# Idle matrix products in an early stage of a two-layer transformer kernel, and a new static order on five engines

### What does this kernel compute?

```python
x = x + attn_a(layernorm(x))   # 32 query heads, 8 key heads, head size 16, rope, causal softmax, dense 512x512 + bias
x = x + ffn(layernorm(x))
x = x + attn_b(layernorm(x))   # the same shapes, other weights and scale, no bias
x = x + ffn(layernorm(x))      # the same weights as the first ffn

def ffn(x):
    result = x @ W_base.T + b_base                       # 512 -> 512
    ax     = x @ A_w.T                                   # rank 16
    probs  = softmax(x @ router_w.T)                     # 8 experts
    mixed  = einsum('bseq,bse->bsq', einsum('bsr,erq->bseq', ax, cores), probs)
    return result + (mixed @ B_w.T) * 2.0
```

### Which lines change?

Three things. First, in the very first product by weights (`QKV` of tile 0, first half) five idle products on zeros (512 columns, fp32) are issued ahead of the wait for the second pair of weight pieces. Second, ahead of each of the eight `nat` steps of tile 0 two idle products are issued (512 columns, bf16, of the constant `sel_sb`); they write to a bank of the turned scores and take no part in the result. Third, the orders of all five queues are rewritten. No other instruction is added or removed.

The diff:

```diff
--- before.py
+++ after.py
@@ -68,7 +68,7 @@
 SCORE_BANKS, WORK_BANKS = 3, 4
 
 
-WARM_START, WARM_SECOND = 15, 7
+WARM_START, WARM_SECOND, WARM_CHUNK, WARM_SCORES = 15, 7, 5, 2
 QRING = 2
 
 
@@ -245,20 +245,20 @@
 
 ORDER = {
     "tensor": spelled("tensor",
-        "cdcdwdgdhghhhhihghchjjhjihjhdcdkghjjhjihjhdgjhkhjjhijjgjhkhjhjjjhhkhojoijhjjhjhjhkkhgjjjhdjhjjhkhjjjhijjhjhkkh"
-        "jjjhjhjojhjojjjigkkhjjhjhkjhrjjjhsjjohjokkjjjuhrjjjhsjjivkkjjrjjJjuvjjjJkkjjCjsjjjCjjDkkoudoDvJGrdsgCvuGJDghhh"
-        "ChdhiDGhdhjGhjghjihjjhhkhjjjhjhjjkhjjgjihhjjkkhjjhjhjjjhjkjjjhkhjjoijjjojkjjjkjjjjkjjjjjjkjjjkkroosvurJsvuJ"),
+        "cddcwdgdghhhhghihhhchjdjihjhdjhcjgjikhjhjgjjhdgjhkjhjhijjjhhkkhjjhjjhjjhoojijhhkkhjjhjjhjgjjhdjhkhjjhjihjhkkhj"
+        "jgjhjoojhjjhjkhhjjjihjhrkkjjhjjhjhjjshjrjojkkjjojhsjijjuvkkjjrujjJjjvjjJkkjjjsjjjjjCCkkDodouvJdgrGDsvuCJGDhhhh"
+        "CgdhihDhGdgGhjjhjhjijhhjjhjkhjjhjhjkgjjihhjjkkhjjhjjhjjhjjhjokjhjjoijkjjjkjjjkjrjjjkjjjsjjjkjjjkkuoovJrsvuJ"),
     "vector": spelled("vector",
-        "abIaIbcIIddecfedafedhahbhhhfehbhchhhhfdcedlhhhefhdfhhhlehhhhhhlfohhphhhlhdhhhqhhehhhhhfolphqhhhrlhshtohrhpsqtl"
-        "rJAJBABCsDCtEldFoepqfJArDBsdeEtFCfJABhhhChDEhFdeDEhFhfdhehhhhhhfhhlhhhhlhhhhoplqlnropsqtrJstJ"),
+        "abcIaIbIIddecfedafedhhfhehbahhhhcfhbdhhedhcefhhflhdhehhlhhhhhhlofphhhhhlhdhhhehqhfhlhohhhhhhrphhqhslhtrohpsqtl"
+        "JABJArBsClDCtEdoeFpfJqArdBDsEteFJCAfhBhhhDCEhdhFeDhEfFdhehhhhfhhhhlhhhhhhlhhopqlrstlnopqrJstJ"),
     "scalar": spelled("scalar",
-        "bcIIIbIcffgIgfIibgcjjibjjfwcgfjjijfnjgjjijjgjjjjjnIfjjIijjjnjjgjjnjjjjjjijjjjfIjjjjjjjjIigjjIjjqnjjrjqjjjjnsjj"
-        "jujjrjjjijqjsjjrujjIjjjBjjnBjjjjCjsjDCFnudfDqrGdBsgFCufGDgBCdFiDGFdfGgjjijjjjjfjjjjjgijjjjIIjjjjjjjnjjnjjjijjj"
-        "jjjjjjjjjjjjqjjjnjjrnsqursu"),
+        "bcIIIIbcffggfIgiwbfcijjbjIfjcgifjjjgjnjjgjjjifjjjIjjjjjnjIijjjjjjgjnjIjjjjijjfjgnjjjjqjjnjjjijjrjjjjIjqjjIjnjs"
+        "jjrjjiIsjujjqjjjjjujjjBnrjjjBjjjjjCCsnDFduIfqdgrGDBsufFCGDBCgFdiDfGFdgGjjjjijjfjjjjjjgijjjjIjjjjjjnjjnjjjijjjj"
+        "jqjjjjjjjrjjjjnjjsjjjnuqrsu"),
     "gpsimd": spelled("gpsimd",
-        "aaddddaaIddnIednepnIdIeenIIpnnqpqIAAqIDnndpDqAdADdDdInInpqnpq"),
+        "aaddddaIaddedIInennpdnIIqpnqnIepeIqAAInDndpAdqDIADdDdInnpnqpq"),
     "sync": spelled("sync",
-        "HHiHiiHiiHiHHiHiJiHHiJiJJiJJ"),
+        "HHiiHiiHHiiHiHHiHJJHiJiiiJJJ"),
 }
 
 UNITS = [unit for step in ORDER["tensor"] for unit in units_of(step)]
@@ -908,7 +908,8 @@
                 pieces = range(KT_HID)[pieces]
                 for k in pieces:
                     if unit in FIRST_PRODUCTS and k % 2 == 0:
-
+                        if unit == FIRST_PRODUCTS[0] and k:
+                            keep_warm(WARM_CHUNK, *zeros)
                         wait_split(pe, 2 * unit[2] + k // 2)
                     nc.tensor.matmul(dst, turned[0][:, k, columns], weights[0][:, k, first:first + width],
                                      start=(opens and k == pieces[0]), stop=False)
@@ -1046,6 +1047,8 @@
                 elif kind == "nat":
                     if at == [0, 0, 0, 0]:
                         pe.wait_ge(masks_loaded, 16 * 5)
+                    if at[0] == 0:
+                        keep_warm(WARM_SCORES, sel_sb[:], sel_sb[:].unsqueeze(1).to_broadcast([P, BANK // P, P]))
                     natural(*at)
                 elif kind == "MT":
                     turn_max(*at)
```

### What does the profiler show before the change?

The page is one execution under the profiler, slowest core; times in us unless marked ns, Lnnn a source line. Parts: engine busy times, 40 slices in busy tenths (PEclk is TensorE's granted clock), DMA queues, the critical chain, the costliest instruction groups (busy, mean ns, idle before and its releaser), DMA issues.

```text
span 223.5 us, 4018 instructions; the slowest of 8 cores (221.2 to 223.5 us)
## 1 busy us (share of the span) xinstructions
PE 211.4 (95%) x1310; PEld 149.8 (67%) x1310; DVE 163.8 (73%) x486; ACT 141.3 (63%) x299; POOL 86.1 (39%) x135
## 2 busy tenths in 40 slices
PE   6879879999999999999999999999999999999983
PEld 5657767957566765757576676998785664635871
DVE  2285985899999999989672917677979999432852
ACT  2542776567788568698375893477476797496220
POOL 3733590225530779151308282561320056103020
PEclk9979976999999999999999999999999999999998
DMA  5987303000300012220000000000051010000011
GB/s 105 288 257 156 128 1 99 3 3 3 100 3 3 15 56 75 70 73 0 3 0 3 23 3 0 0 4 0 0 166 53 0 51 1 1 0 3 0 47 47
DMA packets 7539, 10.30 MB, mean 46 GB/s; under 512 B 2176, under 2 KB 4304, under 8 KB 7520
## 3 DMA queue, kind: packets, MB, share of 16 engines
q1 hardware_dynamic: 7520, 10.06, 15.5%
HBM read 8.91 MB, written 0.52 MB: 42 GB/s over the span
## 4 chain that ended last, share of the span: by engine, by line
PE 72%; DVE 9%; DMA 8%; ACT 3%; POOL 3%; issue 2%; SPq 1%; DVEq 0%; ACTq 0%
PE scores L997 13%; PE work L967 12%; PE ctx_ps L1016 12%; PE work L913 8%; PE work L919 7%; PE work L915 7%; PE work L896 6%; PE scores L1002 5%; DMA stage<-in_wd 4%; DMA x_sb<-in_x 4%; PE work L1095 1%; DVE rowmax L1228 1%; ACT QT L660 1%; POOL w_lo L616 1%; DVE stats L1141 1%
## 5 line engine op out<-in xcount | busy, mean ns | idle before, releaser
L769 ACT ACTIVATE probs<-scores 128x512 f32<-128x512 f32 (+1 forms) x128 | 67.0, 571 | 20.8 <-PE scores L997 11.2
L997 PE MATMUL scores<-QT,KT 128*128 128x512 f32 (+1 forms) x128 | 48.4, 438 | 0.0
L967 PE MATMUL work<-KT,QT 128*128 128x384 f32 (+11 forms) x144 | 44.9, 390 | 1.4 <-ACT QT L660 0.7
L1224 DVE CUSTOM_DVE_ANT_0 work<-work,seen_sb 128x288 f32<-128x288 f32 (+7 forms) x64 | 34.9, 601 | 2.4 <-PE work L967 2.3
L967 PEld LDWEIGHTS work<-KT,QT 128*128 128x128 f32 x144 | 25.8, 196 | 14.6 <-issue 7.1
L1016 PE MATMUL ctx_ps<-probs,V 128*32 128x512 f32 (+1 forms) x256 | 30.5, 574 | 0.0
L997 PEld LDWEIGHTS scores<-QT,KT 128*128 128x128 f32 x128 | 23.6, 193 | 10.0 <-ACT probs L769 3.4
L557 POOL TENSOR_TENSOR rstd<-veps,neghalf 128x1 f32<-128x1 f32 x14 | 8.3, 595 | 44.0 <-DVE veps L1143 37.6
L580 POOL TENSOR_TENSOR rot<-qk,sin_sb 128x160 f32<-128x160 f32 (+1 forms) x24 | 13.6, 588 | 27.3 <-DVE qk L1167 19.5
L913 PE MATMUL work<-w_hi,xT_hi 128*128 128x384 f32 (+1 forms) x64 | 20.6, 338 | 2.3 <-DVE w_lo L1359 2.1
L1228 DVE TENSOR_REDUCE rowmax<-work 128x2 f32<-128x128 f32 (+7 forms) x48 | 19.8, 462 | 3.0 <-PE work L976 3.0
(11 more groups left out here) (130 smaller groups left out, 437.2 us busy)
## 6 DMA issues: line engine op xcount, KB each, us to landing
stage<-in_w SPq DMA_DIRECT2D x6, 384.0 KB, 3.2
stage<-in_wd SPq DMA_DIRECT2D x4, 512.0 KB, 7.8
stage<-in_wf SPq DMA_DIRECT2D x2, 536.0 KB, 3.5
x_sb<-in_x SPq DMA_DIRECT2D x4, 256.0 KB, 6.7
probs<-in_w SPq DMA_DIRECT2D x2, 384.0 KB, 7.6
x_own<-x_sb SPq DMA_DIRECT2D x4, 128.0 KB, 2.6
b_sb<-in_b SPq DMA_DIRECT2D x2, 192.0 KB, 7.9
QT<-minus_max SPq DMA_DIRECT2D x24, 4.0 KB
```

Source lines behind the costliest of these rows:

```text
L769: nc.scalar.activation(probs[:, s % RING, lo:hi], scores[:, s % SCORE_BANKS, lo:hi], ACT.Exp).then_inc(exp_done, 1)
L967: ins = nc.tensor.matmul(bank(unit)[:, 0:len(gs) * keys], QT[:, n % QRING, q, j * P:(j + 1) * P], KT[:, layer, gs[0]:gs[-1] + 1, 0:keys], ...
L997: ins = nc.tensor.matmul(scores[:, s % SCORE_BANKS, lo:hi], KT[:, layer, g, i * P:(i + 1) * P], QT[:, n % QRING, g // 2, lo:hi], start=Tru ...
L1224: drained(nc.vector.tensor_tensor_reduce(bank(unit)[:, 0:keys], bank(unit)[:, 0:keys], seen[:, BANK - keys:BANK], 1.0, MASKED, ALU.add, AL ...
```

### How long did it take before?

| quantity | us |
|---|---|
| time before, median of 3 executions | 228.25 |
| lowest and highest of the three | 227.17, 228.4 |
| the profiled execution, its own time | 225.69 |
| span of its slowest core (core 6) | 223.5 |
| spans of the 8 cores | 221.2 to 223.5 |
| TensorE busy in the span of core 6 | 211.4 (95%) |
| VectorE, ScalarE, GpSimd busy | 163.8, 141.3, 86.1 |

### What was predicted before the run?

TensorE is busy without a gap from about 38 us, so the stretch before it decides. Gains of 3.15, 1.97 and 0.3 less costs of 3.7 and 0.5 give -1.2 us; from 228.25, with a little for later stages, 226.8 us (224.5 to 229.3).

### Did it help?

The edit saved 0.56% of the run time.

| | before | after |
|---|---|---|
| median of 20 executions, us | 227.63 | 225.76 |
| ratio after to before, 95% interval | | 0.9944 (0.9921 to 0.9967) |
| the profiled execution, us | 225.69 | 226.66 |
| span of its slowest core, us | 223.5 | 224.5 |
| TensorE busy in that span, us | 211.4 | 211.9 |

The kernel is 0.56% faster, about 1.3 us. The medians are over all executions; the ratio leaves out those in a slower state, in which one die shows a lower granted clock or the time is over 1.5% above the fastest. The two profiled executions alone would say the opposite: that of before was one of its shortest, and in that of after two cores (3 and 6) got their last weight pieces late. So what follows compares stages by equal work, or many executions.

The account below looks back on a forecast made before the run.

Parts of the forecast that it names:

- Idle products keep the clock up from 31 to 38 us: TensorE, 31 to 38 us, granted clock 0.55: if idle products hold the clock, 0.45 x 7.00 = 3.15 us comes back.
- The gaps of 26 to 38 us are filled: TensorE gaps of 1.49 + 0.48 = 1.97 us vanish, partly by tile 2's weight products; ScalarE's earlier copies add no further gain.
- the strongest way to the other side: Tile 0: copies and row maxima still pace, clock partly drops; 1.6 and 1.97 us lost, near 230 us; chance of slower 0.21.
- The price of the products: Sixteen idle products ahead of tile 0's natural scores cost TensorE 0.23 us each, 3.7 us together.
- The sum of the early stage: Early stage: -3.15 - 1.97 - 0.3 + 3.7 + 0.5 = -1.2 us, the -0.3 being the five products near 11.6 us.
- new waits: Early stage: an allowance of 0.5 us added as a cost beside the sixteen products.
- the five were counted as 0.3 us more: Five products near 11.6 us fall into a 1.22 us wait; of 1.4 us lost to clock in 14 to 17 us, 0.3 counted.
- the clock term: TensorE, 31 to 38 us: gain from the full clock, taken as 0.45 x 7.00 = 3.15 us.
- A little for the reordered later stages: Stages behind the early one: their new order gives a small unitemised gain beyond the 1.2 us, within the 226.8 us forecast.

### Why the prediction came close, and what in it was missed

The forecast was 226.8 us (224.5 to 229.3): 1.2 us less than the 228.25 us of the time before for the early stages, and about 0.25 us less for the later ones. The change measured 225.76 us, 0.56% less than before (0.33 to 0.79%), about 1.3 us. The mechanism in the early stage was right. That the size came out so close is luck: the early gain was put 0.9 us too small, and a loss of about 2 us behind it was put as a small gain.

**The main cause.** The idle products hold TensorE's clock, above all the sixteen ahead of tile 0's natural scores. On one chip, with the new orders in all three kernels, the mean span of a core was 223.72 us with no idle product added, 222.48 us with the sixteen and 222.22 us with the five as well: 1.5 us from the products, 1.24 of them from the sixteen. The time lost to the lower clock level (1.2 instead of 2.4 GHz; the span times one minus the mean granted clock) fell with it from 4.94 to 1.46 and 0.44 us a core. The new orders as a whole bring nothing: alone they measured 0.9972 (0.9945 to 1.0000) and 1.0003 (0.9972 to 1.0034) of the time before. They are two parts of opposite sign, about 2 us each. With the products in the old orders the mean core took 222.32 us, and with the new orders up to 125 us besides 220.16 us, 0.9831 (0.9787 to 0.9874) of the time before; with nothing but the orders behind 125 us new it went from 223.11 to 225.19 us, 1.0078 (1.0052 to 1.0104).

**"Idle products keep the clock up from 31 to 38 us": right.** The clock was 0.55 there in the slowest core before and 1.00 after. With the new orders and no idle product it was 0.50 and 0.61 in the same core of two executions. The Trainium skill, "TensorE: Matmul & The Clock Gate", section "What's actually happening", has the throttled state as the default and activity as what releases it; the traces agree, as the clock was 0.50 to 0.81 in all 40 cores traced without the sixteen products and 1.00 in all 48 traced with them. The gaps alone do not decide it, though the prediction put the half clock down to them: one core with the products in the old orders idled 1.39 us between 26 and 31 us and kept the full clock, while one with the new orders alone idled 0.71 us there and lost it.

**"The gaps of 26 to 38 us are filled, also because ScalarE no longer converts the output weights ahead of tile 0's copies": right, and more than a side remark.** The gaps went from 1.97 to 0.22 us. Neither the products nor the orders do that alone. Between two points at which the same real products have been done, around 24 and 48 us, the mean of six cores was 24.23 us in the kernel before and 24.20 us with the products in the old orders; it was 23.79 and 24.24 us in two executions of the new orders without products, and 22.47 us with both, within 0.03 us in every core. In the old orders the products do bring the clock to 1.00, but in core 0 TensorE stood idle for 1.67 of 12 us: 0.6 us for query and key copies of ScalarE, which had waited 1.5 us for the weights' transfer, and 1.0 us for VectorE's key copies and row maxima. So the strongest way to the other side in the prediction, that copies and maxima pace tile 0, is in part what the old orders show, without the loss to 230 us that it forecast. In the new orders one wait of 0.2 us is left. Which of the rewritten orders removed the others was not separated.

**The price of the products: slightly too high.** Sixteen were put at 3.7 us, 0.23 us each. The chain of waits has two in 0.43 us, so sixteen cost 3.4 us. The Trainium skill, same page, section "Back-to-back issue gap", gives N/2.4 + 2.5 ns for an isolated product at the full clock, by which 512 columns are an estimated 216 ns, and the trace agrees with 215 ns.

**The sum of the early stage: mis-sized.** Clock, gaps, products and new waits summed to -0.9 us for 26 to 38 us (the five were counted as 0.3 us more). By equal work the stage gained 1.76 us. The terms that were off: the clock had been below 1.00 in 26 to 31 us too (0.95 in the core the sum was made from, 0.81 and 0.72 in two others), the products cost 0.3 us less, and the new waits are 0.22 us of gaps where 0.5 us was added on top of filled gaps. The other way, the clock term took 0.45 x 7.00 us where TensorE had been busy for 6.52 us, so 0.2 us was counted both as lost clock and as a gap. The five brought 0.26 us of mean core on the chip where that was tested.

**"A little for the reordered later stages": wrong.** This is the step that failed: it was put as a gain of about 0.25 us, and it is a loss of about 2 us. The orders behind 125 us cost 1.8 us by equal work (68.79 to 70.61 us between the same two points of work), and putting the old ones back took 2.0 us off. Where they alone were new they cost 2.1 us in five of six cores; the sixth lost 3.5 us, 1.2 of them in one wait for a transfer. TensorE idled 1.24 to 1.39 us between 142 and 154 us in the eight cores after, against 0.01 to 0.02 us before. The new order has the transpose of the router's mixture (`uT`) with only one feed-forward product (`F`) between it and the router's product, where the old one had three steps. VectorE's `u` wasn't ready, and TensorE waited 0.9 us for it, and 0.3 us more for the rotated keys. Where the rest of the 1.8 us lies was not separated. The prediction read the trace only up to 45 us and took 170 us of a rewritten order as neutral or slightly better.

**What stays open.** The stages do not add up to the whole gain. From about 24 us to the end the six cores took 194.90 us in the profiled execution before and 194.67 us in that after, 0.2 us less, while over many executions on one chip the mean core fell by 0.84 us (223.06 to 222.22) and the slowest core by 1.2 us (224.71 to 223.51 on average). The profiled execution of before has a mean core of 222.6 us where its executions average 223.1, so a part lies in what single traces do not show: where the clock falls, the stage from 24 to 48 us varies, and in another execution with the same order and nothing added to it, it took 24.58 us instead of 24.23. The same holds for the products in the old orders: they measured 0.9926 (0.9891 to 0.9960) and a mean core 0.8 us below that of before, though their one trace has the stage as long as before. And the gain is not shown for every chip. On another one the change without its five products took 1.0026 (0.9999 to 1.0052) of the time before, the change without its sixteen 1.0030 (1.0003 to 1.0057), and the whole change was not measured; there the mean core was 222.91 us with the sixteen and 223.44 us with only the five.

### What carries over to other kernels?

What idle products are worth depends on what else the engine waits for. Here 3.4 us of them left the early stage as long as it was (24.20 us) in orders in which TensorE waited for copies, maxima and, behind them, a transfer, and took 1.3 to 1.8 us off it in orders without these waits. Over many executions they brought 0.8 us of mean core in the former and 1.5 us in the latter, so the single traces understate them in the former. Judge a rewritten order stage by stage, between points at which both orders have done the same work; a whole-kernel time of -0.6% here hid -1.8 and +1.8 us, and keeping only the early part gave -1.7% (1.3 to 2.1%, from five executions).

### What did the runs show that was not expected?

Lost clock, the span times one minus the mean granted clock, does not say what holding the clock will bring: it fell by 4.4 us a core with the whole change, and the time fell by about 1.2 us. Between the new orders without and with products it fell by 4.5 us for 1.5 us of span. The products that bought it took 4.7 us of TensorE themselves (sixteen in 3.4 us, five in 1.3 us), part of it where TensorE had been idle before: the gaps of 26 to 38 us went from 1.97 to 0.22 us.

A ratio of half a per cent did not carry from one chip to another. The change without its five products measured 1.0026 (0.9999 to 1.0052) on one chip and 0.9957 (0.9925 to 0.9990) on another; the kernel before had medians of 226.15 and 226.94 us there. In its traces the stage from 24 to 48 us took 22.48 and 22.47 us on the two. Why the ratio differs was not found.
